# Three identity products in each of eight places of TensorE's attention step

### Which function is being tuned?

```python
def _L0_attn_ref(x, ...):
    B, N, DIM = (8, 2048, 64); HEADS, LOCAL_HEADS, WINDOW = (8, 1, 64); MLP_HIDDEN = 256
    ...
    h = layer_norm(x, norm1_g, norm1_b)
    q = h @ Wq.T
    kv = h @ Wkv.T
    ...
    lout = local_attn(lq, lk, lv)     # softmax within windows
    gout = linear_attn(gq, gk, gv)    # softmax(q) @ (softmax(k).T @ v)
    attn = jnp.concatenate([lout, gout], axis=1)
    y = attn.transpose(0, 2, 1, 3).reshape(b, n, c) @ Wproj.T + bproj
    x = x + y
    h2 = layer_norm(x, norm2_g, norm2_b)
    m = jax.nn.gelu(h2 @ W1.T + b1, approximate=False) @ W2.T + b2
    return x + m
```

### Which lines change?

`keep_warm(bank)` writes three products of the identity with itself, 128 columns each, into the first 128 columns of a bank whose contents are not needed at that moment. Part b_ calls it three times in a step, with waits for `ctx_sb` and `prob` placed ahead of two of the calls; part c calls it five times, of which one with `B01` behind two waits and one behind a wait for `hnew`. The waits make sure that the bank is dead. Whatever a bank receives there is overwritten by the next product.

```diff
--- before.py
+++ after.py
@@ -815,6 +815,11 @@
             def pair_columns(p):
                 return slice(128 * p, 128 * p + 128)
 
+            def keep_warm(bank):
+
+                for _ in range(3):
+                    mm(bank[:, 0:128], ident[:, :], ident[:, :], **one)
+
             def hidden_layer(k):
 
                 m, i = k // 2, k % 2
@@ -887,24 +892,30 @@
                     m.then_inc(S("ctx_ps"), 1)
                 if c:
 
+                    after(pe, S("table"), C)
+                    keep_warm(B7)
                     pe.wait_ge(S("n2"), C + 1)
-                    after(pe, S("table"), C)
                     for p in range(P2):
                         m = tr(B7[:, pair_columns(p)], cenC[:, 2 * p:2 * p + 2, :].rearrange("t b c -> t (b c)"), ident[:, :])
                     m.then_inc(S("n2T_ps"), 1)
                 if c:
+                    after(pe, S("resT_sb"), A + 1 if a else 0)
+                    after(pe, S("gelu"), C)
+                    keep_warm(B01)
                     pe.wait_ge(S("n2T_sb"), C + 1)
                     after(pe, S("resT_sb"), A + 1 if a else 0)
                     hidden_layer(1).then_inc(S("hid_ps1"), 1)
                     pe.wait_ge(S("n2T_sb"), C + 1)
                     after(pe, S("resT_sb"), A + 1 if a else 0)
                     hidden_layer(0).then_inc(S("hid_ps0"), 1)
+                    keep_warm(B7)
                     pe.wait_ge(S("gelu_chunk1"), C + 1)
                     hidden_layer(3).then_inc(S("hid_ps3"), 1)
                     pe.wait_ge(S("gelu_chunk0"), C + 1)
                     hidden_layer(2).then_inc(S("hid_ps2"), 1)
                 if c:
 
+                    keep_warm(B7)
                     for k in (2, 3):
                         pe.wait_ge(S("gelu" if k == 2 else f"gelu_chunk{k}"), C + 1)
                     for q, k in enumerate((1, 0, 3, 2)):
@@ -912,11 +923,15 @@
                     m.then_inc(S("mlpT_ps"), 1)
                 if b_:
 
+                    pe.wait_ge(S("ctx_sb"), B + 1)
+                    keep_warm(B5)
                     pe.wait_ge(S("qs"), B + 1)
-                    pe.wait_ge(S("ctx_sb"), B + 1)
                     for p in range(P2):
                         m = tr(B5[:, pair_columns(p)], qs[:, 2 * p:2 * p + 2, :].rearrange("t b c -> t (b c)"), ident[:, :])
                     m.then_inc(S("qsT_ps"), 1)
+                if b_:
+                    pe.wait_ge(S("prob"), B + 1)
+                    keep_warm(B34)
                 if c:
 
                     pe.wait_ge(S("mlpT"), C + 1)
@@ -949,12 +964,15 @@
                     m.then_inc(S("local_ps"), 1)
                 if b_:
 
+                    keep_warm(B34)
                     pe.wait_ge(S("O"), B + 1)
                     for p in range(P2):
                         m = tr(B6[:, pair_columns(p)], O[:, 2 * p:2 * p + 2, :].rearrange("t b c -> t (b c)"), ident[:, :])
                     m.then_inc(S("OT_ps"), 1)
                 if c:
 
+                    pe.wait_ge(S("hnew"), C + 1)
+                    keep_warm(B7)
                     pe.wait_ge(S("z"), C + 1)
                     for p in range(P2):
                         m = tr(B7[:, pair_columns(p)], cenC[:, 2 * p:2 * p + 2, :].rearrange("t b c -> t (b c)"), ident[:, :])
```

### What does the profiler show before the change?

One profiled execution on the slowest core, in us unless ns is written; L12 is line 12 of the kernel. 1 busy time (PEld: TensorE's weight loads), 2 busy tenths in 40 slices (PEclk: granted clock), 3 DMA queues, 4 the chain that ended last, 5 costly groups with the idle time before them and its releaser, 6 DMA issues. The chain is left out here.

```text
span 3769.4 us, 43902 instructions
## 1 busy us (share of the span) xinstructions
PE 3058.5 (81%) x13746; PEld 2374.8 (63%) x13746; DVE 2554.0 (68%) x5178; ACT 1929.0 (51%) x5472; POOL 2657.5 (71%) x2356
## 2 busy tenths in 40 slices
PE   5899989898854888884899999999999999998000
PEld 4677767676643656553677777777777777776000
DVE  6698777768653656553456777777778777777367
ACT  3666666666423454552455555555555555554012
POOL 3577787778437775775777777777777777776484
PEclk9999999898956778886999999999999999999555
DMA  2000000010112211111122323332333223331733
GB/s 96 9 23 20 23 20 23 20 34 23 34 74 61 43 40 41 32 22 43 49 61 77 76 68 82 80 91 64 84 84 85 74 66 84 85 83 36 149 106 76
DMA packets 176063, 220.37 MB, mean 58 GB/s; under 512 B 112467, under 2 KB 142610, under 8 KB 167922
## 3 DMA queue, kind: packets, MB, share of 16 engines
q10 hardware_dynamic: 23184, 121.65, 9.2%
q1 hardware_dynamic: 99106, 76.64, 7.5%
q0 software_dynamic: 53568, 19.73, 5.6%
HBM read 128.40 MB, written 71.06 MB: 53 GB/s over the span
## 5 line engine op out<-in xcount | busy, mean ns | idle before, releaser
L1541 POOL DMA_INDIRECT gathered<-scratch_node_src,gather_index x1280 | 1253.7, 979 | 405.7 <-issue 389.8
L1603 PE MATMUL rows_ps<-table_plane,window_hot 128*128 128x512 f32 x6144 | 1483.9, 400 | 29.6 <-ACT quarter_rows L1708 22.2
L1603 PEld LDWEIGHTS rows_ps<-table_plane,window_hot 128*128 128x128 f32 x6144 | 1151.2, 189 | 357.2 <-issue 62.2
L389 PE MATMUL conv_out<-conv_in,w_conv 128*128 128x512 f32 x3600 | 900.8, 414 | 154.1 <-DVE conv_in L194 99.4
L389 PEld LDWEIGHTS conv_out<-conv_in,w_conv 128*128 128x128 f32 x3600 | 703.5, 196 | 350.6 <-issue 127.7
L1655 ACT ACTIVATE near_squared<-source_rows,window_rows 128x256 f32<-128x256 f32 x768 | 348.5, 502 | 457.4 <-PE rows_ps L1603 457.0
L1789 DVE TENSOR_SCALAR window_hot<-source_rows,window_rows 128x256 fp32r<-128x256 f32 x768 | 250.2, 367 | 300.8 <-PE rows_ps L1603 299.2
L1804 DVE COPY_PREDICATED rows_ps<-window_bits,rows_ps 128x512 f32<-128x512 int32 (+1 forms) x768 | 427.3, 556 | 17.9 <-PE rows_ps L1603 4.7
L226 DVE TENSOR_TENSOR keys<-keys 128x1024 f32<-128x1024 f32 x232 | 332.5, 1474 | 40.1 <-DMA keys<-keys 37.2
L1658 ACT ACTIVATE window_hot<-near_squared,one_column 128x512 fp32r<-128x512 f32 x384 | 277.6, 723 | 12.5
L480 ACT ACTIVATE relu<-relu,stat 128x128 f32<-128x128 f32 (+1 forms) x384 | 158.5, 503 | 169.8 <-POOL stat L551 169.8
(11 more groups left out here) (336 smaller groups left out, 4368.1 us busy)
## 6 DMA issues: line engine op xcount, KB each, us to landing
source_rows<-scratch_src_rows ACTq DMA_DIRECT2D x32, 1536.0 KB
scratch_edge_state<-state ACTq DMA_DIRECT2D x32, 768.0 KB
gathered<-scratch_node_src,gather_index POOLq DMA_INDIRECT x1280
scratch_expert_out<-expert_out ACTq DMA_DIRECT2D x16, 1024.0 KB, 4.0
ring<-gathered SPq DMA_DIRECT2D x32, 400.0 KB, 2.9
x_raw<-in_x_dram ACTq DMA_DIRECT2D x16, 768.0 KB, 4.2
scratch_res<-normed ACTq DMA_DIRECT2D x16, 512.0 KB, 2.7
res_group<-scratch_res SPq DMA_DIRECT2D x16, 512.0 KB, 6.6
```

The lines of the kernel that those rows point to most:

```text
L389: m = nc.tensor.matmul(out[:, bank, :].rearrange("p (b j) -> p b j", j=J), wt(a), src[par][:, b, :, dd, kh:kh + J], start=(i == 0 and q == ...
L1541: pool.indirect_dma_start(stage[par][:, f, :], None, d["node_src"], off(ap=idx[par][:, f:f + 1], axis=0))\
L1603: m = mm(gps[b % 2][:, t, :], pick_hot[b % 2][:, k, 128 * t:128 * t + 128], planes[plane][:, k, :, :].rearrange("p h c -> p (h c)"), start ...
```

### What were the times without the change?

| | |
|---|---|
| time, median of 3 runs | 3774.37 us (3774.24 to 3775.44) |
| the profiled execution: its time, its span | 3771.28 us, 3769.4 us |
| mean granted TensorE clock | 0.892 |
| TensorE products, busy | 3058.5 us (81%) |
| VectorE, ScalarE, GpSimd busy | 2554.0, 1929.0, 2657.5 us |

### Did it help?

The kernel now needs 0.56% less time.

The changed kernel takes 3752.99 us (median of 5 runs, 3749.6 to 3756.76) beside 3774.37 us; the ratio is 0.9944 with an interval of 0.9929 to 0.9958. It is 21 us faster, where 54 us were forecast. The time lies above the forecast range.

A forecast was written before the change was run, and what follows sets the result against it. The prediction took TensorE's serial chain at a falling clock to bound the attention stage: a 34.6 us step would fall to 30.4 us at full clock, 3.4 us was taken, times 16 is 54 us, giving 3720 us, range 3692 to 3765.

The forecast's parts named there:

- the state of the clock: TensorE in the attention stage: full clock expected for most but not all of each step, instead of 0.80 to 0.84.
- The step that failed: Attention stage: 12 us a step at half clock, nearly all busy, would shrink to about 6 us at full clock.
- The clock term: TensorE in the attention stage: half clock for some 36% of a step, 12 us, which the added products would mostly remove.
- The path term: Attention stage: TensorE as link of a serial chain, so 3.4 us saved a step, 54 us over sixteen, reaches the end.
- the prediction's rule: Attention stage: busy time at TensorE's half clock halves at full clock, and the time saved shortens the step.
- Steps taken as alike: Attention stage: each of sixteen steps was given the same 3.4 us gain, 54 us in all.
- The cost of the groups: Ahead of the first centred transpose and the MLP transpose: two groups outside waits, charged 1.8 us a step.
- The way to a slower kernel: Attention stage: clock still falls, groups cost some 2.5 us a step beyond their waits; about 3814 us, slower chance 0.10.
- The step itself: Attention stage: 104 hidden-layer records in 450 us, eight a step, read as 13 steps of 34.6 us each.

### Why was the prediction wrong?

The prediction said that the change keeps TensorE at its full clock and makes the kernel 54 us faster, to 3720 us, with a range of 3692 to 3765 us. It became 21 us faster, 3753 us. The direction and the state of the clock held; the gain that was forecast was two and a half times the measured one.

**Main cause of the measured gain.** TensorE's clock rose in the hidden layer and the MLP product of each step, which lie between its first and last centred transpose and are on the path. Over fifteen steps these two took 125 us instead of 152 us. The stretch ahead of the hidden layer, from the power for the last norm on, gave 8 us more, and the stretch behind the MLP product took 14 us back: together the 21.5 us between the traces. With three groups only around them the kernel took 3759.7 us, 0.9954 of the kernel before; with three groups only in the tail and ahead of the first centred transpose it took 3774.0 us, no change within the interval of the ratio (0.9984 to 1.0003).

**The step that failed: all half-clock time was taken as time on the path.** The prediction turned 12 us a step at the half clock into 6 us of gain. The clock term was right: the mean over 460 us of the stage rose from 0.81 and 0.85 to 0.97 and 0.98, 134 us less at the half clock. The path term was wrong. In the tail of a step and the head of the next, from the power for the last norm to the end of the next step's first centring product, GpSimd works through a list of its own: two powers, four elementwise operations and six indirect transfers of 0.97 us with 0.30 us between them, 15.8 us in all. TensorE's projections and transposes run beside it. More than half of the stage's half clock lay there, 114 of 195 us. The change took 95 us of it away, worth 47 us by the prediction's rule. The list became 5 us shorter over fifteen steps, and the way from its end to the hidden layer 3 us: 39 us of the price were hidden.

Three findings bear this out. In the kernel before the list took 16.06 us in a step at a mean clock of 0.89 and 15.80 us in one at 0.68; it took 15.9 us at 0.68 in the kernel with groups only around the hidden layer and the MLP product, and 16.0 us at 1.00 in the changed one. In the one step in which GpSimd has no indirect transfers there, the same stretch fell from 15.73 to 12.23 us. And with the scatter left out, in the second half of the stage, the same groups were worth 32 us instead of 21 us (3761.1 to 3729.2 us), and the changed step was 31.0 us, near the 30.4 to 31.2 us that the prediction had for TensorE alone. Beside the changed kernel's 3753.0 us this is 24 us, but the kernel before lost 15 us by the same cut, so the scatter had taken about 11 us, a third of the missing 33 us, from the worth of the groups. In the first half of the stage six gathers stand in the scatter's place and the list is as long; that they hide the clock there in the same way is argued from the trace and was not tested by a run.

What is hidden is not all of it. The kernel with groups in the middle alone took 3759.7 us, and with those of the tail added 3743.3 us. The trace of the first shows TensorE 2.7 us late at the first centred transpose, which costs 1.3 us at the hidden layer. The tail groups alone brought nothing because the clock then fell in the hidden layer and the MLP product, where nothing hides it: from the end of GpSimd's list to its next power for the last norm, half clock rose from 81 to 142 us over the fifteen steps, and the step from 34.8 to 36.4 us.

The Trainium skill, in "TensorE: Matmul & The Clock Gate", section Terms, has for throttled time the rule "Penalty ≈ this × (1 − K/N)", which is half of the time at the half clock. By that rule the 134 us are worth 67 us, an estimate from that page; 21 us were measured, so here it is an upper bound, and the measurement decides. The prediction made the same assumption from the rows.

The sign of it could be read ahead of the run. In the kernel before, GpSimd's list between the two centring products took as long in a step with much half clock as in one with little, and in the steps with the scatter it has no wait for data in it. The prediction had seen TensorE wait 0.20 us for GpSimd at the first centred transpose, in one step. That wait by itself says little: from 1250 to 1700 us it came up twice, and in the other steps TensorE came later than GpSimd, by up to 3 us. GpSimd's own list over the same microseconds was the thing to read.

**A term that was left out: what waits behind the MLP product.** From the end of the MLP product to the MLP transpose the fifteen steps took 24.0 us before and 38.4 us after. So 14 us of the 27 us that the full clock won in the hidden layer and the MLP product were given back. Eight of the 14 us lie in the first half of the stage, where VectorE counts edge keys, and six in the second. There the two groups ahead of the query transpose and the MLP transpose have four of the six: without them the stretch took 9.2 us in eight steps instead of 13.5 us.

**Steps taken as alike.** The prediction gave all sixteen steps the same gain. In the steps in which VectorE counts edge keys, the eviction of the MLP output stands behind two counts of about 3.8 us that start when ScalarE's exponential is done. A faster MLP product then only makes TensorE come earlier to a wait that remains, up to 1.6 us. With the counts moved into VectorE's idle time ahead of that exponential the changed kernel took 3734.1 us, 0.9901 of the kernel before instead of 0.9944. How much of this the kernel before would gain by itself was not tried, so the 16 us (0.0043 of 3774) are not all part of the missing clock gain.

**The cost of the groups.** The prediction charged 1.8 us a step for two groups that do not vanish in a wait: the one ahead of the first centred transpose and the one ahead of the MLP transpose. The second was real: with it and its neighbour ahead of the query transpose taken out, a step of the second half of the stage became 0.6 us shorter and the kernel took 3743.3 us, 0.9923 of the kernel before instead of 0.9944. The first costs little, as TensorE mostly waits for GpSimd there (0.77 us in one step, 0.24 us late in another). The charge was more than twice too high, so it was not the groups' cost that took the gain that was forecast.

**The way to a slower kernel.** The prediction's case for the other side, that the clock still falls and the groups add 2.5 us a step, came up only when groups were missing, in the kernel with three groups in the tail alone and its step of 36.4 us, and even there the whole kernel was not slower.

**The step itself.** The prediction took 34.6 us from thirteen hidden layers in 450 us. The mean of the fifteen steps was 35.4 us, with 31.4 to 37.8 us for single ones; this error is small beside the others.

### What carries over to other kernels?

Time at TensorE's half clock is worth something only where the chain of waits runs through TensorE; before pricing it, read the lists of the other engines over the same microseconds, and look for one without a wait for data. Where one is found, its length is the floor of that stretch, and its issues of indirect transfers count in full. Products that only keep the clock up belong first in waits of the stretch that is on the path, and where two stand between a product and the next product of the chain, they are paid for. Two sets of them are to be measured together as well as apart: here one set was worth nothing alone and some 12 us beside the other.

### What did the runs show of the hardware?

- Six records of a 128-column fp32 product (three products) take 0.83 us at the full clock. With two such groups where TensorE had waited 0.97 and 1.32 us, the mean granted clock was 1.00 through GpSimd's list in ten of fifteen steps, and in none before; the projection took 1.06 us instead of 1.92 us in the step shown.
- Keeping the clock up in one stretch moved the fall to another. With groups in the tail only, the clock fell from 1.00 to 0.50 in a wait of 2.16 us ahead of the hidden layer, and half clock from there to the last norm rose from 81 to 142 us over fifteen steps.
- GpSimd's indirect transfers took time in its own list: most are 0.97 us and 0.30 us of issue, and twelve a step are 15 us of a step of 33.3 us. The Trainium skill, in "GPSIMD Engine Reference", section 8, Key points, says to use GpSimd for indirect and gather transfers, "only option". In this kernel too every indirect transfer is on GpSimd.
